# A perceiver layer on one core: order of the context loads, last rows and expert weights in the DMA queue

### Which function is being tuned?

```python
x = x + xattn(_layernorm(x), ctx, ctx)          # 257 keys for each of 64 batches
x = x + attn(_layernorm(x), ...)                # 16 heads, rope, causal
h = _layernorm(x).reshape(-1, 256)              # 2048 rows
gates = softmax(h @ gate_W)
tk_g, tk_i = top_k(gates, 2)
tk_g = tk_g / (sum(tk_g) + 1e-08)
out = h
for e in range(8):
    out = out + cw[:, e:e+1] * (relu(h @ W1[e] + b1[e]) @ W2[e] + b2[e])
x = x + out
```

```python
def xattn(q_in, k_in, v_in):
    q = q_in @ Wq.T + bq
    k = k_in @ Wk.T + bk
    v = v_in @ Wv.T + bv
    return softmax(q @ k.T / 16) @ v
```

### What was edited?

SP now issues the x and context load of group a + 2, then the store of group d's normed rows, then the last rows of group a + 2, then the expert weights. The last rows increment a semaphore of their own, last_loaded, on which DVE waits ahead of the mix; PE's wait for the context counts ctx_in alone. In the prologue both groups' last rows are issued behind the context of group 1. A few semaphores are merged or dropped, and DVE has two more waits, on work done long before.

```diff
             def load_context(g):
                 src = ctx[bass.ds(g.index() * GB, GB)]
                 sp.dma_start(ctx_in[:, g.p]...).then_inc(ctx_loaded[g.p], 16)
-                sp.dma_start(ctx_last[:, g.p],
-                             src[:, S - 1:S].broadcast_to([GB, T, D])).then_inc(ctx_loaded[g.p], 16)
+
+            def load_last_rows(g):
+                src = ctx[bass.ds(g.index() * GB, GB)]
+                sp.dma_start(ctx_last[:, g.p], src[:, S - 1:S].broadcast_to([GB, T, D])).then_inc(last_loaded[g.p], 16)
...
             load(Group(0, 1))
+            for c in range(2):
+                load_last_rows(Group(0, c))
...
             def slot(a, b, d, c, f):
-                if a is not None and not (isinstance(a.i, int) and a.index() + 2 >= G):
+                following = a is not None and not (isinstance(a.i, int) and a.index() + 2 >= G)
+                if following:
                     load(Group(a.i, a.c + 2))
-                run((load_expert, a), (store, d))
+                run((store, d))
+                if following:
+                    load_last_rows(Group(a.i, a.c + 2))
+                run((load_expert, a))
...
             def bias_score_end(g):
-                nc.vector.tensor_tensor(qbk[...], ALU.add).then_inc(s["qbk_ready"], 1)
+                nc.vector.tensor_tensor(qbk[...], ALU.add)
...
             def own_places(c):
                 dve.wait_ge(s["places_ready"], c.count())
+                if isinstance(c.i, int) and c.index() > 0:
+                    dve.wait_ge(s["place_slot_ready"], c.count(1))
...
             def cross_mix(a):                       # DVE
+                dve.wait_ge(last_loaded[a.p], a.visits() * 16)
                 dve.wait_ge(s["mix_ps"], a.count())
...
             def self_end(d):
+                if isinstance(d.i, int) and d.index() >= 2:
+                    dve.wait_ge(s["x3_ready"], d.count(2))
...
             def turn_context(g, b):                 # PE
                 if b == 0:
-                    pe.wait_ge(ctx_loaded[g.p], g.visits() * 32)
+                    pe.wait_ge(ctx_loaded[g.p], g.visits() * 16)
```

More of the change, by code:

```diff
@@ L360, in perceiver_layer @@
         ctx_loaded = [sem("ctx_loaded0"), sem("ctx_loaded1")]
+        last_loaded = [sem("last_loaded0"), sem("last_loaded1")]
         out_stored = sem("out_stored")
-        ones_set, power_set, fused, fused_copied, fused_bias, bias_copied = (
-            sem(n) for n in ("ones_set", "power_set", "fused", "fused_copied", "fused_bias", "bias_copied"))
-        names = ("stats1 mv1 eps1 rstd1 xn1 xn1T_ps xn1T_ready x_bv_ready qbk0 qbk_ready qkT_ps qkT_ready "
+        ones_set, constants_set, fused, fused_copied, fused_bias, bias_copied = (
+            sem(n) for n in ("ones_set", "constants_set", "fused", "fused_copied", "fused_bias", "bias_copied"))
+        names = ("stats1 mv1 eps1 rstd1 xn1 xn1T_ps xn1T_ready x_bv_ready qbk0 qkT_ps qkT_ready "
                  "turned ctxT_ready scores smax_ready ebias_ready probs_ready recip1 probsT_ps probsT_ready "
@@ L376, in perceiver_layer @@
         rows_stored = [sem("rows_stored0"), sem("rows_stored1")]
-        slots_empty, spare_set, spare_stored, gate_in, w1_in, w2_in, exp_b_in, tri_ready = (
-            sem(n) for n in ("slots_empty", "spare_set", "spare_stored", "gate_in", "w1_in", "w2_in", "exp_b_in", "tri_ready"))
+        slots_empty, spare_stored, gate_in, w1_in, w2_in, exp_b_in, tri_ready = (
+            sem(n) for n in ("slots_empty", "spare_stored", "gate_in", "w1_in", "w2_in", "exp_b_in", "tri_ready"))
         scattered = [sem("scattered0"), sem("scattered1")]
@@ L437, in _ @@
                     sp.dma_start(b1_cols[:, :, m], b1[:, m * P:(m + 1) * P].rearrange("e p -> p e")).then_inc(exp_b_in, 16)
-            sp.wait_ge(spare_set, 1)
+            sp.wait_ge(constants_set, 2)
             sp.dma_start(normed_rows[N:N + P], exp_scaled[:, 0]).then_inc(spare_stored, 16)
@@ L499, in _ @@
             nc.gpsimd.memset(eps[:], LN_EPS)
-            nc.gpsimd.memset(power[:], -0.5).then_inc(power_set, 1)
-            pool.wait_ge(power_set, 1)
-            nc.gpsimd.memset(exp_scaled[:, 0], 0.0).then_inc(spare_set, 1)
+            nc.gpsimd.memset(power[:], -0.5).then_inc(constants_set, 1)
+            pool.wait_ge(constants_set, 1)
+            nc.gpsimd.memset(exp_scaled[:, 0], 0.0).then_inc(constants_set, 1)
             nc.gpsimd.memset(routed_before[:], 0.0)
@@ L798, in bias_score_end @@
                 dve.wait_ge(s["qbk0"], g.count())
-                nc.vector.tensor_tensor(qbk[:, g.p, 1:2], qbk[:, g.p, 0:1], bqbk[:], ALU.add).then_inc(s["qbk_ready"], 1)
+                nc.vector.tensor_tensor(qbk[:, g.p, 1:2], qbk[:, g.p, 0:1], bqbk[:], ALU.add)
             norm1(Group(0, 0))
```

### What does the profiler show before the change?

The page is one execution under the profiler, slowest core; times in us unless marked ns, Lnnn a source line. Parts: engine busy times, 40 slices in busy tenths (PEclk is TensorE's granted clock), DMA queues, the critical chain, the costliest instruction groups (busy, mean ns, idle before and its releaser), DMA issues.

```text
span 475.0 us, 13385 instructions
## 1 busy us (share of the span) xinstructions
PE 399.6 (84%) x4785; PEld 331.9 (70%) x4785; DVE 246.1 (52%) x922; ACT 216.6 (46%) x488; POOL 180.9 (38%) x266
## 2 busy tenths in 40 slices
PE   7577799989998899999999297777989999999900
PEld 6444577767776777777777186666979999999800
DVE  2023366757766676776777344453434334334336
ACT  1232465555545555466554315342545555555300
POOL 1011133444344434444343342444444455554310
PEclk9578899999999999999999679997999999999965
DMA  8932553356424653355512110212222222222169
GB/s 230 231 86 83 168 157 119 81 161 178 121 87 141 166 168 107 84 160 166 184 40 70 45 24 13 57 22 69 68 61 68 75 68 68 79 69 79 34 217 335
DMA packets 49356, 52.75 MB, mean 111 GB/s; under 512 B 16784, under 2 KB 36432, under 8 KB 49296
## 3 DMA queue, kind: packets, MB, share of 16 engines
q1 hardware_dynamic: 42368, 39.78, 29.3%
q0 software_dynamic: 4768, 10.28, 7.1%
q10 hardware_dynamic: 2176, 2.10, 1.4%
HBM read 42.65 MB, written 9.76 MB: 110 GB/s over the span
## 4 chain that ended last, share of the span: by engine, by line
PE 45%; DMA 25%; DVE 12%; SPq 6%; issue 5%; POOL 3%; ACT 1%; ACTq 1%; DVEq 1%; POOLq 0%
DMA ctx_last<-in_ctx 22%; PE xa L1366 13%; PE gp L1417 5%; PE sa L1417 5%; DVE k_heads L893 4%; PE xa L1260 4%; PE sa L1187 4%; PE turn L1393 4%; PE turn L1157 4%; DMA w<-choice_rows 2%; SPq L405 2%; PE sa L1134 2%; DVE qT L884 2%; PE turn L1134 1%; SPq L401 1%
## 5 line engine op out<-in xcount | busy, mean ns | idle before, releaser
L1366 PEld LDWEIGHTS xa<-ctxT,ctx_in 128*128 128x128 f32 x624 | 78.0, 197 | 3.0 <-issue 1.0
L1366 PE MATMUL xa<-ctxT,ctx_in 128*128 128x128 f32 x624 | 78.8, 281 | 0.6 <-ACT ctxT L743 0.6
L592 POOL DMA_INDIRECT choice_rows<-exp_scaled,ids x39 | 38.2, 979 | 61.7 <-DVE exp_scaled L1083 60.9
L1157 PE MATMUL turn<-cst,ctx_in 128*128 128x128 f32 x256 | 42.4, 295 | 19.6 <-DMA ctx_last<-in_ctx 18.8
L630 ACT COPY ctxT<-turn 128x512 f32<-128x512 f32 x64 | 37.2, 589 | 40.0 <-PE turn L1157 40.0
L1157 PEld LDWEIGHTS turn<-cst,ctx_in 128*128 128x128 f32 x256 | 32.1, 151 | 24.8 <-DMA ctx_last<-in_ctx 13.6
L512 POOL TENSOR_TENSOR var_eps<-mean_var,eps 128x1 f32<-128x1 f32 x48 | 9.9, 206 | 101.1 <-DVE mean_var L778 99.4
L581 POOL DMA_INDIRECT ctxT<-normed_rows,ids x39 | 37.7, 967 | 22.2 <-issue 11.4
L1068 DVE TENSOR_TENSOR ctxT<-xa,b_cols 128x512 f32<-128x512 f32 x39 | 27.0, 691 | 35.7 <-PE xa L1366 31.9
L737 ACT COPY ctx_in<-w 128x1024 f32 x39 | 40.8, 1045 | 8.4 <-issue 6.5
L552 POOL DMA_INDIRECT slots<-slot_row,place_slot x32 | 32.3, 1010 | 23.3 <-DVE place_slot L877 13.8
(11 more groups left out here) (165 smaller groups left out, 835.6 us busy)
## 6 DMA issues: line engine op xcount, KB each, us to landing
ctx_in<-in_ctx SPq DMA_DIRECT2D x16, 1024.0 KB
w<-in_W SPq DMA_DIRECT2D x16, 512.0 KB, 7.1
x_in<-in_x SPq DMA_DIRECT2D x16, 128.0 KB, 2.2
ctx_last<-in_ctx SPq DMA_DIRECT2D x16, 128.0 KB
normed_rows<-xn SPq DMA_DIRECT2D x16, 128.0 KB, 4.5
w<-choice_rows ACTq DMA_DIRECT2D x8, 256.0 KB, 7.7
w<-choice_rows SPq DMA_DIRECT2D x8, 256.0 KB, 7.2
out<-x SPq DMA_DIRECT2D x8, 256.0 KB, 6.2
```

The source lines that it names most:

```text
L592: nc.gpsimd.indirect_dma_start(out=choice_rows, out_offset=bass.IndirectOffsetOnAxis(ap=ids[:, t.slot, 2:3], axis=0), in_=exp_scaled[:, t. ...
L1157: last = nc.tensor.transpose(turn[(b + 1) // 2 % 2][:, (c * SK + k) * P:(c * SK + k + 1) * P], ctx_in[:, g.p, b, k, c * P:(c + 1) * P], ident)
L1366: last = mm(xa[t.pair][:, m * P:(m + 1) * P], w1_now[:, t.pair, k, m * P:(m + 1) * P], xgT[:, t.pair, k], start=(k == 0), stop=(k == DC - 1))
```

### How long did it take before?

| | |
|---|---|
| median of 3 runs | 479.34 us |
| profiled execution | 476.85 us, span 475.0 us |
| PE busy | 399.6 us (84%) |
| PE weight loads | 331.9 us (70%) |
| DVE, ACT, POOL busy | 246.1, 216.6, 180.9 us |
| granted TensorE clock, mean | 0.933 |
| chain that ended last | PE 45%, DMA 25%, DVE 12%; the line "DMA ctx_last<-in_ctx" 22% |

### Did it help?

New time over old: 0.961, so faster.

The changed kernel takes 458.9 us (median of 4 runs; 458.57 to 459.37) beside 477.62 us for the kernel before (4 runs; the forecast started from 479.34, the median of three of them): a ratio of 0.961, 95% interval 0.9557 to 0.9664. The 458.9 us lie 0.1 us under the forecast range. The profiled execution has a span of 456.7 us against 475.0.

The account below looks back on a forecast made before the run. PE's idle time at the first turn of each context, 18.8 us in 15 slots, was to go: 15 us steady plus some 2 early, less 2, so 479.3 - 15 = 464 us, range 459 to 471.

Parts of the forecast that it names:

- The wait: PE at the first turn of the next group's context: 18.8 us idle in 15 slots, wholly gone in steady slots.
- Its first term: Steady slots of the cross attention: the whole wait goes, twelve at about 1.25 us, 15 us.
- The term for the first slots: First three slots: PE arrives earlier at the turn, so only part of the wait goes, some 2 us.
- The other term, two microseconds taken off: Of the 17 us gained, 2 lost to waits turning into others, on ACT copies or a clock not full at the start.
- Sharing of the DMA engines: Context load in the slots: last rows and weights share its engines; undisturbed it completes by about 161, ahead of 161.87.
- The rival: Shortened slots: weights behind the store overlap the next context, time 481 us; chance within 1% 0.07, slower by over 1% 0.03.

Follow-up runs that it names:

- the second profile of the changed kernel: The changed kernel run once more with no edit, beside the kernel before on one chip: 460.85 us against 477.44, ratio 0.9636.

### Why was the prediction right in its direction and mis-sized in its terms?

**The wait.** The prediction said that PE stands still once per slot for last rows that it does not need, and that this wait would go. It did. This is the main cause of the measured gain: PE waited on a semaphore that counted both the context (1024 KB), which it reads, and the last rows (128 KB), which it does not. With the last rows on a semaphore of their own and nothing moved in the queue, the kernel took 465.18 us instead of 475.43, 10.3 us (11.7 by the ratio) of the some 17 to 19 of the whole change. The other some 6 to 8 us come with the new order of the transfers in the prologue and in the slots; how they divide between the two is open. PE's idle time on DMA ahead of the turns fell from 18.8 to 7.3 us by that alone, and to 3.6 us in the changed kernel.

**The steady slots.** The step that failed is how the waits were shared out over the stages. Its first term, "twelve steady slots at about 1.25 us, 15 us", was far too large. 1.25 us was the mean of 18.8 us over 15 waits, and the slot looked at, with 1.32 us, seemed to confirm it. By stage it is 10.0 us in the first four waits and 8.8 us in the eleven after 60 us, 0.8 us each. The eleven slots between the fifth and sixteenth load took 165.5 us before and 157.3 after: 8.2 us (SP issues one load of x per slot, which counts them). They are now at 14.3 us each in the mean, seven of them at 14.0 or 14.1, and PE is busy nearly throughout (138.0 us of the 140 from 100 us on in the second profile of the changed kernel).

**The early slots.** The term for the first slots, "only part goes, some 2 us", failed the other way, and it is what carried the time under the range: up to the fifth load the changed kernel gained 10.0 us. 6.9 us are waits of PE (10.0 down to 3.1). Some 2.7 us are clock: behind waits of 2.89 and 1.86 us the first matmuls of two slots ran at about half speed in the kernel before (16 matmuls of the scores in 1.94 us) and at full speed after (1.08 us). That the standing still lowered the clock was shown by filling PE's waits in the kernel before with useless transposes: the 16 matmuls took 1.08 us in both slots, though the whole time did not fall measurably (475.83 us beside 477.44). The two errors, 6.8 us too much and 8.0 too little, nearly cancelled, which was luck: the sum was 15 us where 18.7 was measured. The sum also started from 479.3 us, and the kernel before measured 477.62 beside the changed one. Together these put the time 5.1 us under the 464 forecast and 0.1 us below the range.

**The other term, two microseconds taken off** for waits that turn into others and for a clock that is not full, had the wrong sign: no new wait of such size showed up (of PE's other waits the one that grew most went from 0.4 to 0.9 us), and the clock gave time back.

**Sharing of the DMA engines.** The prediction had the context itself delayed by the 640 KB of last rows and expert weights issued behind it. Mostly it was not: with both still right behind it, it landed after 6.4 us in the median, and after 6.2 with both moved. What they cost is smaller and lies in some slots: moving the weights behind the store and changing nothing else gave 3.7 us of time (471.69 us instead of 475.43), and 2.6 us in the steady slots. Whether late weights give anything beyond the semaphore and the new prologue is open: without them the kernel took 461.95 us, with them 460.85 on the same chip, which the measurement can't tell apart, though the steady slots of the traces are 2 us shorter.

**The prologue** was not in the sum. Issuing both groups' last rows behind the second context brings that context forward: it is issued at 13.3 to 14.6 us in four profiles with this order and at 15.4 to 15.9 in four without. The issue that is moved away takes 0.7 us; where the rest comes from is open. Profiles with this order reach the third load 2.6 us earlier in the mean, with a spread of 3.3 us among themselves. The whole times do not agree on what this is worth. On one chip the changed kernel with the old order took 462.64 us, and with the new order but the last rows close to the context in the slots 462.48. The kernel before with the last rows on their own semaphore took 465.18 us, and with the new order on top 461.95, but on another chip.

**The rival**, that weights issued behind the store would run into the next context, did not happen: in the steady slots of the changed kernel they are issued at least 7.5 us ahead of the next load (in one slot at 145.22 and 153.36), and there the longest weight transfer takes 6.3 us.

### What carries over to other kernels?

Let each consumer wait only for the transfer that it reads: a small transfer on the semaphore of a large one holds the reader back to its own landing, here 0.8 us per steady slot. Before multiplying a mean wait by a count, split the waits by stage, since their mean hides where they are. And a wait of TensorE in a stretch where its clock is not steady can cost more than its length (1.35 us on top of a wait of 2.89): look at the matmuls right behind it. Whether the whole kernel gains by it is another matter; here the waits filled with useless transposes gave no time that could be measured.

### What was not expected of the hardware?

- A 1 MB load lands in about the same time (6.4 against 6.2 us in the median) with 640 KB issued right behind it in the same queue as without. Only the longest landings in the slots differ: 8.9 and 8.1 us in two profiles with the weights right behind the context, 7.2 to 7.6 in four with the weights behind the store. The Trainium skill, page "DMA: Bandwidth & Descriptors", section on why a DMA increments its semaphore by 16, explains that the count is made of increments by engines that finish independently; a count of 32 over two transfers therefore ends with the last engine of both, which is what the kernel before waited for.
- Behind a wait of 2.89 us the same matmuls took 1.94 us, and 1.08 us when all but 0.71 us of the wait was filled with useless transposes. With the same code the clock came back at different times: one profile of the changed kernel has 1.00 from 25 us on, the second 0.78 between 25 and 30 us and 1.00 from then on, and kernels with the same prologue differ by up to 3.3 us at the third load.
